# Storing each adjacency block in seven parts behind the evictions of the next block

### Which function is being tuned?

```python
def _L0_gnn_ref(nodes, edge_attr, senders, receivers, W1, b1, W2, b2):
    agg = jax.ops.segment_sum(edge_attr, receivers, num_segments=N_NODES)
    x = jnp.concatenate([agg, nodes], axis=1)
    h = jax.nn.relu(x @ W1 + b1)
    return h @ W2 + b2
...
agg = jax.ops.segment_sum(x[src], dst, num_segments=x.shape[0])     # L1
h = (1.0 + eps) * x + agg
...
x = _layernorm(x + _L0_gnn_ref(x, edge_attr_128, src, dst, ...), axis=-1)
x = _layernorm(x + _L1_gnn_ref(x, edge_index, ...), axis=-1)
x = _layernorm(x + _L2_gnn_ref(x, edge_index, ...), axis=-1)
x = _layernorm(x + _L3_gnn_ref(x, edge_index, edge_attr_16, ...), axis=-1)
```

### What does the change do?

The store of a block is split into seven parts of 128 x 1750 elements, the same parts that the dense products load later. The part n of block t - 1 is issued by ScalarE behind the eviction 2n + 1 of block t. The last block has no next one, so its seven parts are issued together behind it. A buffer is taken again when seven landings have been counted in place of one.

```diff
@@ sp, before the dense products @@
             for n in range(2):
-                sp.wait_ge(adj_stored[n], 16 * ((NP + 1 - n) // 2))
+                sp.wait_ge(adj_stored[n], 16 * SL * ((NP + 1 - n) // 2))
@@ act @@
+            def store_part(t, s, n):
+
+                if n == 0:
+                    act.wait_ge(key_copied, 2 + NU * (t + 1))
+                act.dma_start(block_part(t, n), part_a[s][:, QS * n:QS * (n + 1), :].rearrange("p q w -> p (q w)")
+                              ).then_inc(adj_stored[s], 16)
+
             def copy_block(t, v, s, first):
 
                 if not first:
-                    act.wait_ge(adj_stored[s], 16 * v)
+                    act.wait_ge(adj_stored[s], 16 * SL * v)
...
                     act.activation(to[:, x:x + size, :, :], ps_k[n % 2][:, 0:size, :].rearrange("p x (q r) -> p x q r", r=WN), ACT.Copy
                                    ).then_inc(key_copied, 1)
                     x += size
+                    if n % 2 and not (first and s == 0):
+                        store_part(t - 1, 1 - s, n // 2)
                 copy_agg(2 * (t + BUILD_AT) + 1, 1)
-                act.wait_ge(key_copied, 2 + NU * (t + 1))
-                act.dma_start(adj_d[bass.ds(t, 1), :, :].rearrange("b r w -> r b w"),
-                              part_a[s].rearrange("p q w -> p (q w)").unsqueeze(1)).then_inc(adj_stored[s], 16)
...
             copy_block(NP - 1, NP // 2, 0, False)
+            for n in range(SL):
+                store_part(NP - 1, 0, n)
```

More of the change, by code:

```diff
@@ L1038, in _ @@
             for n in range(2):
-                act.wait_ge(adj_stored[n], 16 * ((NP + 1 - n) // 2))
+                act.wait_ge(adj_stored[n], 16 * SL * ((NP + 1 - n) // 2))
             act.wait_ge(key_ready, len(SETS) * NP)
```

### Where does the old version spend its time?

One profiled execution on the slowest core, in us unless ns is written; L12 is line 12 of the kernel. 1 busy time (PEld: TensorE's weight loads), 2 busy tenths in 40 slices (PEclk: granted clock), 3 DMA queues, 4 the chain that ended last, 5 costly groups with the idle time before them and its releaser, 6 DMA issues.

```text
span 3795.9 us, 72229 instructions
## 1 busy us (share of the span) xinstructions
PE 2632.6 (69%) x21924; PEld 2197.0 (58%) x21925; DVE 1568.6 (41%) x3763; ACT 697.5 (18%) x1090; POOL 1377.1 (36%) x1445
## 2 busy tenths in 40 slices
PE   1688888888789961899868992216666129994355
PEld 0565666667589841798547981116666129994344
DVE  5565556412310065100121003358888774442157
ACT  0276667524200051000110000000000000000023
POOL 4211111111100002000320005567777887777765
PEclk9898999888799985999989995558777555555577
DMA  4476666621188713887238872259899448995521
GB/s 117 119 250 230 241 235 235 242 84 44 46 301 298 254 36 99 301 298 263 69 94 276 298 256 32 32 126 187 180 183 182 108 134 242 244 246 164 159 70 42
DMA packets 582270, 665.93 MB, mean 175 GB/s; under 512 B 265780, under 2 KB 453235, under 8 KB 578352
## 3 DMA queue, kind: packets, MB, share of 16 engines
q1 hardware_dynamic: 283296, 408.63, 32.9%
q10 hardware_dynamic: 248712, 181.95, 17.9%
q0 software_dynamic: 50208, 74.70, 8.5%
HBM read 505.51 MB, written 159.93 MB: 175 GB/s over the span
## 4 chain that ended last, share of the span: by engine, by line
PE 38%; POOL 25%; DMA 15%; issue 11%; DVE 5%; SPq 3%; ACT 2%; DVEq 0%; ACTq 0%; POOLq 0%
POOL rows L846 23%; PE ps L1444 21%; DMA ea<-in_edge_attr 7%; PE ps L1339 4%; DMA src_scores<-yb 3%; PE ps L1328 3%; PE ps L1573 1%; PE ps L1344 1%; DMA x_rows<-yb 1%; DMA ub<-in_x 1%; DMA xb<-x_rows 1%; PE ps L1487 1%; DMA wloop<-loop_weight,end_i 1%; PE ps L1488 1%; PE ps L1586 1%
## 5 line engine op out<-in xcount | busy, mean ns | idle before, releaser
L846 POOL DMA_INDIRECT rows<-x_rows,src_i x832 | 875.0, 1052 | 260.7 <-issue 253.3
L1444 PE MATMUL ps<-slices,wide 128*128 128x250 f16 x7350 | 795.3, 271 | 50.7 <-DVE wide L2085 50.7
L1444 PEld LDWEIGHTS ps<-slices,wide 128*128 128x128 f16 x7350 | 716.4, 97 | 129.3 <-issue 42.0
L1394 PE MATMUL ps<-weighted,slices 128*128 128x57 f32 x1664 | 376.8, 420 | 223.9 <-DVE wide L1988 127.9
L1394 PEld LDWEIGHTS ps<-weighted,slices 128*128 128x128 f32 x1664 | 361.9, 331 | 238.6 <-DVE wide L1988 140.4
L1644 PE MATMUL ps<-slices 128*128 128x75 bf16 x4992 | 281.6, 227 | 147.1 <-DVE slices L2346 119.5
L1644 PEld LDWEIGHTS ps<-slices 128*128 x4992 | 262.5, 116 | 166.1 <-issue 162.2
L1339 PE MATMUL ps<-rows,weighted 128*32 128x128 f32 x2000 | 290.7, 293 | 93.5 <-DMA ea<-in_edge_attr 91.7
L2091 DVE TENSOR_SCALAR wide<-ps,scale 128x250 f32 (+1 forms) x75 | 35.8, 478 | 761.3 <-PE ps L1444 761.3
L886 POOL TENSOR_TENSOR ea_one<-ea,ones 128x64 f32<-128x64 f32 x250 | 111.1, 446 | 566.7 <-DMA ea<-in_edge_attr 546.0
L1339 PEld LDWEIGHTS ps<-rows,weighted 128*32 128x32 f32 x2000 | 213.4, 117 | 147.3 <-issue 132.8
(11 more groups left out here) (351 smaller groups left out, 3460.9 us busy)
## 6 DMA issues: line engine op xcount, KB each, us to landing
slices<-adjacency SPq DMA_DIRECT2D x525, 437.5 KB, 4.2
rows<-in_edge_attr SPq DMA_DIRECT2D x250, 256.0 KB
x_of_edges<-rows SPq DMA_DIRECT2D x208, 256.0 KB
slices<-x_of_edges ACTq DMA_DIRECT2D x208, 256.0 KB
adjacency<-wide ACTq DMA_DIRECT2D x13, 3062.5 KB, 10.4
adjacency<-slices ACTq DMA_DIRECT2D x12, 3062.5 KB, 10.7
slices<-src_low ACTq DMA_DIRECT2D x52, 512.0 KB
rows<-x_rows,src_i POOLq DMA_INDIRECT x832
```

Source lines behind the costliest of these rows:

```text
L846: pool.indirect_dma_start(out=packed[i][:, c, :], out_offset=None, in_=table, in_offset=bass.IndirectOffsetOnAxis(ap=rows_of, axis=0)).the ...
L1394: mm = pe.matmul(ps_a[i][:, width * h:width * (h + 1)], rows3[i][:, n, :], weighted[:, i, n, :, :].rearrange("p h w -> p (h w)"), start=(c ...
L1444: mm = pe.matmul(ps_d[b], high_low[:, part, QS * s + q, :], slices[:, s, PN * q:PN * (q + 1)], start=(s == 0 and q == 0 and part == 0), st ...
```

### How fast was the old version?

| what | value |
|---|---|
| time, median of 3 | 3793.37 us (3782.12 to 3794.45) |
| profiled execution | 3797.45 us, span 3795.9 us |
| first and last store of a block issued | 184.9 us, 737.2 us |
| busy in 230.20 to 437.00 us | PE 178.07, ACT 142.43, DVE 119.73, POOL 30.78 us |
| DMA share and rate there | 0.66, 238 GB/s |
| granted clock 448 to 450, 450 to 456, 458 to 464 us | 0.89, 0.50, 1.00 |
| TensorE busy 448 to 450 us | 0.00 of 2.00 us |

### What did the forecast say?

With TensorE's stalls nearly gone, ScalarE's eviction loop was to bound each block: 15.7 + 0.3 + 4.2 + 0.4 us, so 20.6 in place of 23.0, 24 times, 58 us less. Forecast 3735 us, between 3690 and 3780.

### What happened to the run time?

The edit saved 2.4% of the run time.

The kernel with the parts takes 3697.3 us (median of 3, 3696.35 to 3699.19) against 3793.37 us before: a ratio of 0.9758, 95% interval 0.9739 to 0.9778. That is 96 us less, where 58 us were forecast; the time lies inside the stated range, and the time saved was underestimated.

What follows compares the result with a forecast made beforehand.

Steps and rivals of the forecast that it cites:

- The price of the burst is 4 to 4.5 us a block: Adjacency-building stage: small loads wait behind each 3 MB store; TensorE's idle time plus half clock cost 4 to 4.5 us a block.
- The block by TensorE alone: Building stage: with nearly all of the burst's price gone, a block takes about 18.6 us by TensorE alone.
- The 78.1 us of idle time it started from: Building stage before the change: TensorE idles 78.1 us as small loads wait behind stores, 3.3 us a block.
- the last block keeps its stall: End of the building stage: the last block still leaves in one burst, so its stall stays.
- The last part's landing becomes ScalarE's new wait: Between blocks: ScalarE's next eviction into the same buffer must wait until the last part has landed, 4.2 us.
- the size of that loop: ScalarE's loop per block: evictions 15.7, issue 0.3, landing 4.2, other issues 0.4; 20.6 us in place of 23.0.
- The 0.4 us allowed for the other six issues: ScalarE's loop: six issues of 0.34 us each mostly hide behind evictions of 1.3 us; 0.4 us a block allowed.
- The evictions up to the last: ScalarE's loop: 14 evictions at 1.172 us less the last, 0.73 us, make 15.7 us a block.
- The way to the slower side: ScalarE's loop: issues hold it 0.5 us each, last part lands in 5 us; 24.0 us a block, 3817 us; slower 0.06.

### Why was the prediction right in its direction and too small in its size?

**The main cause.** One 3 MB store takes 10.4 us to land, and the loads of a window of edges (256 KB of rows and 32 KB of ea) that are issued just behind it land 9.5 us after the issue of ea, on average. TensorE mostly has 6.5 us of windows in hand at that point, which is its lead. So in the kernel before it idled 77.2 us in 24 blocks, and its clock fell behind most stalls, which stretched the same matmuls from 437.9 to 475.1 us. With seven parts spread over the next block the loads land in time: the 24 slowest took 3.6 us on average. Both numbers fall, 47.2 us of idle time and 37.2 us of slower matmuls, together 84.4 us of the 96 us measured. The change moves the store as well as splitting it, and the place alone is worth half of what was gained in the 24 blocks: with the undivided store issued where the change issues its first part, the loads still took 9.6 us, but the lead there is 7.1 us, TensorE idled 2.5 us a block, and the 24 blocks took 42.5 us less than before (3739.7 us in all, against 3794.5 us beside it). Two more runs confirm the account: with the block stored in two halves of 1.75 and 1.3 MB, spaced out, TensorE idled 0.1 us in 24 blocks (3668.5 us); with the one 3 MB store put in the middle of the block, where TensorE's lead is 5.8 us, it idled 97.1 us (3807.0 us, against 3791.7 us for the kernel before beside it).

The Trainium skill, page "DMA: Bandwidth & Descriptors", section "Issuing engines are not separate DMA queues", says that transfers started by different engines all run on the same 16 DMA engines and interleave. The trace agrees: the late loads came from SyncE's queue, the burst from ScalarE's, and the load took 9.5 us all the same.

**"The price of the burst is 4 to 4.5 us a block": right in kind, a little small.** Against the 437.9 us without any stall, the kernel before spent 114.4 us more in 24 blocks, 4.8 us a block: 3.2 of idle time and 1.6 of half clock. The block by TensorE alone was put at 18.6 us and measured 18.2 us. The 78.1 us of idle time it started from, read from 220 to 760 us, hold the 6.4 us behind the last block; the 24 blocks have 77.1 us, which changes little (3.2 us a block for 3.3). That the last block keeps its stall was right: TensorE idled 6.3 us there, before it 6.4.

**"The last part's landing becomes ScalarE's new wait": right.** ScalarE waited 47.5 us for it in the 24 blocks, and TensorE 30.0 us behind ScalarE. With each part issued one eviction earlier the kernel took 3664.5 us, a block 18.2 us in place of 19.5, so this wait is the 1.3 us a block that the change leaves lying.

**The step that failed is the size of that loop: 20.6 us a block, measured 19.5.** The time from the start of a block's last eviction to the first of the next was put at 4.5 us, of which 0.3 us were the issue and 4.2 us a landing as loads of the same size have it in the dense stage. It measured 4.0 us on average (19.5 less 15.5): the last part is issued 0.14 us after that eviction has started, under it, and landed 3.8 us later (median of 24; over all seven parts the medians are 3.1 to 3.2 us). The 0.4 us allowed for the other six issues were not there, as an issue of 0.34 us runs under an eviction of 1.3 us. The evictions up to the last took 15.5 us against 15.7. That is 0.5 + 0.4 + 0.2 = 1.1 us a block, 26 us in 24 blocks of the 38 us by which the sum was short.

**The remaining 12 us lie outside the blocks.** The profiled executions differ by 101.2 us, of which 16.0 lie behind the stage: from its end to the end of the span they took 3011.5 us before and 2995.5 us after, and 2989.0 to 3006.5 us in the five other kernels, which differ only in how and where a block is stored. The kernel before varied from 3774.92 to 3802.71 us over seven runs. One profile of it cannot tell a real effect from chance there, and no run was spent on it, so this stays open.

**The way to the slower side was priced as issues that hold ScalarE up by 0.5 us each and a landing of 5 us.** Neither came, as the parts were apart. Issues did hold ScalarE up where the seven parts were issued in a row: they kept its queue for 7.0 us and the kernel took 3859.9 us, against 3794.5 us beside it.

### What carries over to other kernels?

A large transfer in the background cost nothing here until it delayed a small load by more than the lead that its ring gives; compare the landing time of the late load with the work in hand at its issue, and look at where in the loop that work is shortest. Few pieces can be enough: halves did as well here as the better of the two schedules with seven parts. When a store is spread over the next step, let its last piece leave early enough to land before its buffer is taken again, since one eviction earlier was worth 1.3 us a block.

The Trainium skill, page "DMA: Bandwidth & Descriptors", section "Rules for kernel authors", advises at least 1 MiB per DMA for the most bandwidth. The halves keep to it and the parts of 437.5 KB do not. In the two schedules without stalls both moved 301 GB/s in the stage, with a DMA share of 0.90 for the halves and 0.95 for the parts. That points the way of the rule, but TensorE set the pace in both, so the time did not show it.

### What did the runs show of the hardware that was not expected?

- Seven stores issued in a row by ScalarE took 6.99 us (7.81 us for the last block's in the kernel after), where a single one takes 0.34 us. They are not alike: on average the first two took 0.34 and 0.35 us, the third 0.54, and each of the last four 1.1 to 1.4 us. SyncE's issue of ea took 1.05 to 1.20 us at times while the burst ran, against 0.33 us. What holds the issue was not isolated.
- The store and the late loads share the DMA engines packet by packet, and the packets differ in size. In the trace of the kernel before, the store issued at 463.10 us moves as 128 packets of 24.5 KB, most of them 0.91 us long and 16 of them at a time. From 464.6 to 468.2 us no packet of rows moves; then, until the store is through, there are 16 packets of rows (2 KB, 0.08 us each) in every 1.0 us. A window of rows is 128 such packets, and about half of them move only behind the store. The parts move as packets of 3.5 KB (0.14 us), the halves as 14.0 and 10.5 KB. How much of the shorter delay comes from smaller packets and how much from less data ahead was not separated.
- A little more idle time cost more than itself. With the 3 MB store moved to the second eviction TensorE idled 2.35 to 2.74 us a block and its clock stayed up in most blocks (14 of 24 took 20.5 to 20.7 us; the others 21.9 to 23.4 us, with slower matmuls in a window or two). In the kernel before it idled 3.2 us on average and in the kernel with the store in mid-block 4.0 us, and the granted clock was 0.52 and 0.55 in the 2 to 3 us behind the stalls shown, so for nearly all of that time at 1.2 and not 2.4 GHz. The slower matmuls cost 12.2 us in 24 blocks beside 59.7 us of idle time with the store moved, and 37.2 beside 77.2 us before. It goes on less steeply: with the store in mid-block they cost 39.3 us beside 97.1.
